# Token statistics: weighted sums of 128-row blocks as 32x32 pieces of diagonal weights

### Which function is being tuned?

```python
w = softmax(einsum('bnkd,do->bnko', blocks, w_proj_w)[..., 0] + w_proj_b[0], axis=-1)   # 16 weights of a token
wmean = einsum('bnk,bnkd->bnd', w, blocks)
diff = blocks - wmean[:, :, None, :]
wvar = einsum('bnk,bnkd->bnd', w, diff * diff)
wstd = sqrt(wvar + VAR_EPS)
bmax = blocks.max(axis=2)
stats = concatenate([wmean, wstd, bmax], axis=-1)
```

### What does the change do?

A 128x128 diagonal matrix is replaced by four 32x32 diagonal pieces, held one above the other in 128 partitions x 32 columns. VectorE writes all 16 weights of a tile in this form with one instruction, from a stack of four 32x32 unit matrices (`fold`), and ScalarE's `spread` is gone. TensorE multiplies each piece by 32 rows of the block on the 32x32 tile (row group r, column group c) of its array; column group c takes block 4q + c, so that each sum is left as four partial sums of four blocks, in four PSUM banks. That is 64 matmuls for 16. ScalarE copies the four banks to SBUF (`parts`), and four matmuls with `fold` add the partial sums across partitions (`folded`). The orders of work on ScalarE and TensorE are new, and `ps_sum` lies in the second half of the first bank.

```diff
+    T = 32
+    R = P // T
...
+        fold = sb("fold", [P, T])
+        diag = sb("diag", [P, XB, BLK, T])
+        part = sb("part", [P, 2, R, D])
...
-        ps_mean = [ctx.enter_context(nc.psum_tensor(f"ps_mean{b}", [P, 512], F32)) for b in range(2)]
-        ps_var = [ctx.enter_context(nc.psum_tensor(f"ps_var{b}", [P, 512], F32)) for b in range(2)]
+        ps_part = [[ctx.enter_context(nc.psum_tensor(f"ps_part{j}{r}", [P, 512], F32)) for r in range(R)] for j in range(2)]
+        ps_sum = [ps_part[j][0][:, D:2 * D] for j in range(2)]
...
-                wait(sp, var_ready, a.t - XB + 1)
+                wait(sp, part_ps[1], a.t - XB + 1)
...
+            dve.wait_ge(ident_steps, 2)
+            dve.tensor_reduce(out=fold[:, :], in_=K.ident[:, :].rearrange("p (r t) -> p t r", r=R), axis=AX, op=ALU.add).then_inc(fold_ready, 1)
+            dve.wait_ge(fold_ready, 1)
...
                 dve.wait_ge(exp_ready, a.t + 1)
-                wait(dve, diag_ready, a.t - 1)
+                wait(dve, part_ps[1], a.t - XB + 1)
                 chain.done(dve.reciprocal(rsum[:, a.b:a.b + 1], esum[:, a.b:a.b + 1]))
-                dve.tensor_scalar(out=w[:, a.b, :], in0=expw[:, a.b, :], scalar1=rsum[:, a.b:a.b + 1],
-                                  scalar2=None, op0=ALU.mult).then_inc(w_ready, 1)
+                dve.scalar_tensor_tensor(out=diag[:, a.k, :, :],
+                                         in0=fold[:, :].rearrange("p (a m) -> p a m", a=1).broadcast_to([P, BLK, T]),
+                                         scalar=rsum[:, a.b:a.b + 1],
+                                         in1=expw[:, a.b, :].rearrange("p (k a) -> p k a", a=1).broadcast_to([P, BLK, T]),
+                                         op0=ALU.mult, op1=ALU.mult).then_inc(diag_ready, 1)
                 maximum(a)
...
+            def parts(a, j):
+
+                act.wait_ge(part_ps[j], a.t + 1)
+                wait(act, (mean_ready, var_ready)[j], a.t)
+                for r in range(R):
+                    last = act.activation(part[:, j, r, :], ps_part[j][r][:, 0:D], ACT.Copy)
+                last.then_inc(part_read[j], 1)
+
             def means(a):
 
                 act.wait_ge(mean_ready, a.t + 1)
                 wait(act, diff_ready, a.t - 1)
-                act.activation(mean[:, a.b, :], ps_mean[a.b][:, 0:D], ACT.Copy).then_inc(mean_copied, 1)
-                act.activation(stats[:, ds(a.t * 3 * D, D)], ps_mean[a.b][:, 0:D], ACT.Copy)
-
-            def spread(a):
-
-                act.wait_ge(w_ready, a.t + 1)
-                wait(act, var_ready, a.t - XB + 1)
-                for k in range(BLK):
-                    last = act.activation(diag[:, a.k, k * P:(k + 1) * P], K.ident[:, :], ACT.Copy, scale=w[:, a.b, k:k + 1])
-                last.then_inc(diag_ready, 1)
...
             def step(a):
-                squares(a.at(-2))
                 weights(a)
-                means(a.at(-1))
-                spread(a)
-                variance(a.at(-3))
+                parts(a.at(-2), 1)
+                parts(a, 0)
+                means(a)
+                variance(a.at(-2))
+                squares(a.at(-1))
             weights(tile(0, XB))
-            spread(tile(0, XB))
+            parts(tile(0, XB), 0)
+            means(tile(0, XB))
             weights(tile(1, XB))
-            means(tile(0, XB))
-            spread(tile(1, XB))
+            parts(tile(1, XB), 0)
+            means(tile(1, XB))
             squares(tile(0, XB))
-            weights(tile(2, XB))
-            means(tile(1, XB))
-            spread(tile(2, XB))
-            over(act, 3, NT, step, per=XB)
-            squares(tile(NT - 2, XB))
-            means(tile(NT - 1, XB))
-            variance(tile(NT - 3, XB))
+            over(act, 2, NT, step, per=XB)
...
+            def weighted(a, j):
+
+                K.hold(pe)
+                for q in range(BLK // R):
+                    for r in range(R):
+                        for c in range(R):
+                            k, rows = q * R + c, slice(r * T, (r + 1) * T)
+                            last = pe.matmul(ps_part[j][r][c * T:(c + 1) * T, 0:D], diag[rows, a.k, k, :],
+                                             x[rows, a.k, k * D:(k + 1) * D], start=(q == 0), stop=(q == BLK // R - 1),
+                                             tile_position=(r * T, c * T))
+                last.then_inc(part_ps[j], 1)
+
+            def folded(a, j, ready):
+
+                pe.wait_ge(part_read[j], a.t + 1)
+                for r in range(R):
+                    last = pe.matmul(ps_sum[j][r * T:(r + 1) * T, :], fold[:, :], part[:, j, r, :], start=True, stop=True,
+                                     tile_position=(0, r * T))
+                last.then_inc(ready, 1)
+
             def mean(a):
                 pe.wait_ge(diag_ready, a.t + 1)
-                wait(pe, square_ready, a.t - 1)
-                for k in range(BLK):
-                    last = pe.matmul(ps_mean[a.b][:, 0:D], diag[:, a.k, k * P:(k + 1) * P], x[:, a.k, k * D:(k + 1) * D],
-                                     start=(k == 0), stop=(k == BLK - 1))
-                last.then_inc(mean_ready, 1)
+                wait(pe, mean_kept, a.t)
+                weighted(a, 0)
+
+            def mean_sum(a):
+                folded(a, 0, mean_ready)
 
             def variance(a):
                 pe.wait_ge(square_ready, a.t + 1)
-                wait(pe, var_copied, a.t - 1)
-                for k in range(BLK):
-                    last = pe.matmul(ps_var[a.b][:, 0:D], diag[:, a.k, k * P:(k + 1) * P], x[:, a.k, k * D:(k + 1) * D],
-                                     start=(k == 0), stop=(k == BLK - 1))
-                last.then_inc(var_ready, 1)
+                wait(pe, var_copied, a.t)
+                weighted(a, 1)
+
+            def variance_sum(a):
+                folded(a, 1, var_ready)
 
             def step(a):
                 mean(a)
+                variance_sum(a.at(-2))
+                mean_sum(a)
                 variance(a.at(-1))
             mean(tile(0, XB))
-            over(pe, 1, NT, step, per=XB)
+            mean_sum(tile(0, XB))
+            mean(tile(1, XB))
+            mean_sum(tile(1, XB))
+            variance(tile(0, XB))
+            over(pe, 2, NT, step, per=XB)
+            variance_sum(tile(NT - 2, XB))
             variance(tile(NT - 1, XB))
+            variance_sum(tile(NT - 1, XB))
```

More of the change, by code:

```diff
@@ L266, in stage_statistics @@
         x = sb("x", [P, XB, BLK * D])
-        diag = sb("diag", [P, XB, BLK * P])
+        fold = sb("fold", [P, T])
+        diag = sb("diag", [P, XB, BLK, T])
+        part = sb("part", [P, 2, R, D])
         wproj = sb("wproj", [P, D])
@@ L278, in stage_statistics @@
         rsum = sb("rsum", [P, 2])
-        w = sb("w", [P, 2, BLK])
-        ps_mean = [ctx.enter_context(nc.psum_tensor(f"ps_mean{b}", [P, 512], F32)) for b in range(2)]
-        ps_var = [ctx.enter_context(nc.psum_tensor(f"ps_var{b}", [P, 512], F32)) for b in range(2)]
+        ps_part = [[ctx.enter_context(nc.psum_tensor(f"ps_part{j}{r}", [P, 512], F32)) for r in range(R)] for j in range(2)]
+        ps_sum = [ps_part[j][0][:, D:2 * D] for j in range(2)]
         const_loaded = K.sem("t_const_loaded")
         ident_steps = K.sem("t_ident_steps")
+        fold_ready = K.sem("t_fold_ready")
         x_loaded = [K.sem(f"t_x_loaded{b}") for b in range(XB)]
@@ L287, in stage_statistics @@
         exp_ready = K.sem("t_exp_ready")
-        w_ready = K.sem("t_w_ready")
+        peak_ready = K.sem("t_peak_ready")
         max_ready = K.sem("t_max_ready")
         diag_ready = K.sem("t_diag_ready")
+        part_ps = [K.sem(f"t_part_ps{j}") for j in range(2)]
+        part_read = [K.sem(f"t_part_read{j}") for j in range(2)]
         mean_ready = K.sem("t_mean_ready")
         mean_copied = K.sem("t_mean_copied")
+        mean_kept = K.sem("t_mean_kept")
         diff_ready = K.sem("t_diff_ready")
-        peak_ready = K.sem("t_peak_ready")
         square_ready = K.sem("t_square_ready")
@@ L383, in _ @@
         def _(act):
-            act.wait_ge(ident_steps, 2)
             def weights(a):
@@ L394, in means @@
                 wait(act, diff_ready, a.t - 1)
-                act.activation(mean[:, a.b, :], ps_mean[a.b][:, 0:D], ACT.Copy).then_inc(mean_copied, 1)
-                act.activation(stats[:, ds(a.t * 3 * D, D)], ps_mean[a.b][:, 0:D], ACT.Copy)
-            def spread(a):
-                act.wait_ge(w_ready, a.t + 1)
-                wait(act, var_ready, a.t - XB + 1)
-                for k in range(BLK):
-                    last = act.activation(diag[:, a.k, k * P:(k + 1) * P], K.ident[:, :], ACT.Copy, scale=w[:, a.b, k:k + 1])
-                last.then_inc(diag_ready, 1)
+                act.activation(mean[:, a.b, :], ps_sum[0], ACT.Copy).then_inc(mean_copied, 1)
+                act.activation(stats[:, ds(a.t * 3 * D, D)], ps_sum[0], ACT.Copy).then_inc(mean_kept, 1)
             def squares(a):
```

(30 more changed lines are left out.)

### What did one profiled run look like?

How to read it: one execution, slowest core, us unless ns; L and a number is a source line. 1 busy time by engine, 2 the same in 40 slices (tenths; PEclk the granted TensorE clock), 3 DMA queues, 4 the chain that set the end, 5 groups by cost and what they waited for, 6 DMA issues and landing times. The chain is left out here.

```text
span 1702.6 us, 28795 instructions
## 1 busy us (share of the span) xinstructions
PE 1460.2 (86%) x9639; PEld 1167.6 (69%) x9639; DVE 1120.6 (66%) x2265; ACT 748.2 (44%) x1351; POOL 731.0 (43%) x433
## 2 busy tenths in 40 slices
PE   3998888889998877775888888898757999999996
PEld 2877777789997554452666666676745777777775
DVE  7999992766664378876787777778464343333345
ACT  3665655411102245652343434344253567666631
POOL 0000000243332059974535445453255766766735
PEclk9999999989996889887999999999858999999998
DMA  5333330000000213513000000000013555565514
GB/s 200 115 133 148 148 111 0 0 1 1 0 0 18 85 42 126 151 48 138 1 1 1 0 0 0 0 0 1 1 51 120 176 224 196 207 226 198 189 38 130
DMA packets 45988, 137.36 MB, mean 81 GB/s; under 512 B 7681, under 2 KB 28513, under 8 KB 39777
## 3 DMA queue, kind: packets, MB, share of 16 engines
q1 hardware_dynamic: 39536, 122.06, 19.8%
q0 software_dynamic: 3072, 8.39, 1.6%
q10 hardware_dynamic: 3312, 6.03, 0.9%
HBM read 118.05 MB, written 18.42 MB: 80 GB/s over the span
## 5 line engine op out<-in xcount | busy, mean ns | idle before, releaser
L2087 PE MATMUL g_u<-g_xg,w_b 128*128 128x256 bf16 x1518 | 171.9, 275 | 1.2 <-POOL w_b L1259 1.2
L2213 DVE TENSOR_TENSOR g_hf<-g_silu,g_u 128x256 f32<-128x256 f32 x186 | 76.0, 421 | 144.3 <-ACT g_silu L2167 144.0
L1653 POOL TENSOR_TENSOR b_fold<-b_feat 128x1024 f32<-128x1024 f32 x32 | 75.1, 2347 | 218.3 <-ACT b_feat L1693 218.3
L2087 PEld LDWEIGHTS g_u<-g_xg,w_b 128*128 128x128 bf16 x1518 | 147.7, 99 | 21.9 <-POOL w_b L1259 1.4
L2101 PE MATMUL g_d<-w_b,g_hb 128*128 128x256 bf16 x1116 | 162.5, 275 | 0.0
L444 PE MATMUL ps_mean<-x,diag 128*128 128x256 f32 x512 | 118.6, 391 | 46.1 <-ACT diag L403 46.1
L1767 PE MATMUL b_ps_f<-wb,b_xb 128*128 128x512 bf16 x576 | 138.6, 388 | 13.9 <-POOL b_xb L1665 11.9
L444 PEld LDWEIGHTS ps_mean<-x,diag 128*128 128x128 f32 x512 | 99.1, 196 | 64.9 <-ACT diag L403 45.9
L2101 PEld LDWEIGHTS g_d<-w_b,g_hb 128*128 128x128 bf16 x1116 | 94.5, 97 | 64.4 <-issue 39.2
L1418 POOL TENSOR_TENSOR h<-h,e_rnd 128x512 f32<-128x512 f32 x64 | 133.1, 2114 | 8.8 <-ACT e_rnd L1474 8.8
L1259 POOL TENSOR_TENSOR w_b<-w_f,w_b 128x2816 bf16<-128x2816 f32 x24 | 132.7, 5529 | 4.1 <-ACT w_b L1244 2.3
(11 more groups left out here) (232 smaller groups left out, 3313.8 us busy)
## 6 DMA issues: line engine op xcount, KB each, us to landing
w_f<-in_f_up SPq DMA_DIRECT2D x24, 1408.0 KB, 6.0
x<-in_x SPq DMA_DIRECT2D x16, 2048.0 KB, 7.5
w_f<-in_f_down SPq DMA_DIRECT2D x24, 640.0 KB, 6.8
e_grow<-gates SPq DMA_DIRECT2D x8, 1024.0 KB, 4.7
slots<-zero SPq DMA_DIRECT2D x1, 5888.0 KB, 18.3
g_xr<-slots SPq DMA_DIRECT2D x23, 256.0 KB, 6.6
expert_outputs<-g_y ACTq DMA_DIRECT2D x23, 256.0 KB, 2.0
e_wu_f<-in_f_up SPq DMA_DIRECT2D x8, 352.0 KB, 5.4
```

Of the source, the lines that this page charges most:

```text
L1653: pool.tensor_tensor(out=fold[:, j, :, :], in0=f[:, :, 0:half], in1=f[:, :, half:F1], op=ALU.add).then_inc(S["folded"], 1)
L2087: last = pe.matmul(ps_u[bank][:, half * SB:(half + 1) * SB], wb[:, slot, wh, w0:w0 + P], x(xh, kc), start=(i == 0), stop=(i == len(parts) ...
L2213: dve.tensor_tensor(out=hf[0:w, n.b, c, :], in0=silu[0:w, c % 2, :], in1=other, op=ALU.mult).then_inc(S["hf_ready"], 1)
```

### How fast was the old version?

| | us |
|---|---|
| median of 3 runs | 1699.77 (1699.54 to 1700.69) |
| the profiled execution's own time | 1704.36 |
| span of its trace | 1702.6 |
| TensorE busy in the span | 1460.2 (86%) |
| VectorE busy | 1120.6 (66%) |
| ScalarE busy | 748.2 (44%) |
| matmuls of the mean, line 444 | 118.6 |
| matmuls of the variance, line 452 | 113.2 |
| diagonal matrices on ScalarE, line 403 | 76.5 |

### What did the forecast say?

VectorE was taken as the limit: 7.4 us more work over 16 tiles, against 3 to 9 us regained, gave the same time or slightly more, 1705 us. The range was 1696 to 1955 us, with slow matmul pieces as the risk.

### Faster or slower?

The edit cost 1.4% of the run time.

The changed kernel took 1725.05 us, the median of four runs (1722.56 to 1730.15), beside 1700.23 us for the kernel before: 1.0143 times as long, 95% interval 1.0128 to 1.0157. The profiled execution took 1730.15 us, with a span of 1728.3 us. It is slower by 25 us, inside the range on record but 20 us above the time that was called likeliest.

What follows compares the result with a forecast made beforehand.

Steps and rivals of the forecast that it cites:

- the range on record: Whole kernel: the predicted time lies between 1696 and 1955 us.
- the time that was called likeliest: Whole kernel: the same time or slightly more, 1705 us; slower by over 0.2% had a chance of 0.65.
- The forecast's own sum: Whole stage: 7.4 us more on VectorE against 3 to 9 us regained, ending within a few us of before.
- VectorE sets the pace: Steady part: VectorE busy 38.77 of 40 us, a tile about 15.6 us; relieving ScalarE or TensorE shortens only start and end.
- VectorE's new instruction adds 0.46 us a tile: VectorE, each tile: 234 ns becomes about the 692 ns of a same-size maximum; 7.4 us over 16 tiles.
- The pieces run side by side: TensorE's packed sums: the 16 tiles must run side by side; otherwise up to some 600 us lost.
- no such 14 us: TensorE, each sum: 64 pieces take about 14 us if second records wait and block the queue; about 240 us more, chance 0.3.
- The 0.55 of chance that lay on slow pieces: TensorE's pieces: queue held 0.3, about 240 us; fully serial 0.1, some 600; roughly former 7 us a sum 0.15, 10 to 50.
- The start and the end give back 3 to 9 us: Mainly the stage's end: VectorE's 5.6 us wait goes, ScalarE's 7.1 us wait becomes packed sum and handovers; 3 to 9 us regained.
- the 5 to 9 us that the forecast gave it: Last variance: packed sum 2 to 6 us, plus four copies, four folding matmuls and their handovers, about 3 us.
- The sum had no term for instructions: TensorE's loop: the forecast counted VectorE work, end waits and matmul execution; it gave no size for fetching instructions.

### Why was the prediction right in direction and range, and 20 us short?

The main cause of the loss is TensorE's instruction supply. The packed form needs 64 matmuls and 64 weight loads for each 16, and the loop of four tiles no longer stays with the engine: the instruction queue moved 0.07 MB in this stage before and 0.61 MB after, about as much as with the loop written out (0.56 MB). At each of the two jumps back TensorE stood still for 6.8 us (3.04 and 3.78, then 3.25 and 3.52). With its loop written out, and nothing else changed, the kernel took 1710.21 us instead of 1725.05: 15 of the 25 us.

A jump of a shorter loop is cheap. The kernel before jumped back after the same tiles, in a loop with about a quarter of the records (64 matmul records a tile, now 272). There the first mean of a turn started after 1.73 us of waiting, and after 1.40 to 1.49 us at the other tiles of the loop, each time until ScalarE's diagonal matrices were there. So a jump took at most 1.73 us and lost at most 0.3:

```profile
144.99 7.17 PE L444 MATMUL ps_mean<-x,diag 128*128 128x256 f32 x32 [1.73 <-ACT diag L403]
...
191.53 7.17 PE L444 MATMUL ps_mean<-x,diag 128*128 128x256 f32 x32 [1.49 <-ACT diag L403]
...
207.34 7.17 PE L444 MATMUL ps_mean<-x,diag 128*128 128x256 f32 x32 [1.73 <-ACT diag L403]
```

The forecast's own sum, 7.4 us more on VectorE less 3 to 9 us regained, gives 1698 to 1704 us; the 1705 us called likeliest lies just above it. Its steps, one by one:

- *VectorE sets the pace, so less work on TensorE and ScalarE shortens no tile.* Right. VectorE was busy 38.77 of 40 us before. With 76.5 us of diagonal matrices gone from ScalarE no tile became shorter: away from the jumps a tile went from 15.56 to 16.18 us. When VectorE's new instruction was done twice, it went to 16.84 us, and the kernel took 1733.48 us, 8.4 more.
- *VectorE's new instruction adds 0.46 us a tile, 7.4 us in all.* Right in size: 752 ns for 234 ns, 0.52 us a tile, 8.3 us in all. With the loop written out 8 to 10 us of the loss stay. In its trace most of the 8.3 us is paid back by shorter waits (VectorE waits 0.3 us for the last mean, before 5.6): the last deviations start 3.0 us later than before. The last variance is copied 8.1 us later; the other 5.1 us come from the order at the end, told below.
- *The pieces run side by side, or the kernel loses 240 us or more.* They do. At a granted clock of 1.00 the 128 records of a sum take 2.74 us, one every 21 ns, where 32 records of the whole array took 7.07 us; at 0.50 they take 4.5 to 5.5 us. (1.00 is the higher of TensorE's two clock levels, 2.4 GHz, 0.50 the lower, 1.2 GHz.) The Trainium skill, "TensorE: Matmul & The Clock Gate", Part 3, says that matmuls on different tiles of the array overlap while they start in program order; the trace agrees with the overlap, by these 2.74 us for 128 records of 371 to 398 ns each. The forecast feared that the second record of a float32 piece holds up the queue; no such 14 us are seen. The 0.55 of chance that lay on slow pieces was misplaced, and it is what stretched the range far enough to hold the result. That 1725 us lies inside is luck: none of these slow pieces came.
- *The start and the end give back 3 to 9 us.* This step failed by size and sign. VectorE's wait for the last mean did shrink, from 5.6 to 2.3 us. But from the start of the last deviations to the last copy it takes 23.9 us instead of 15.4. Of these 8.5 us, 7.2 are a wait that the forecast didn't have: ScalarE now squares the last tile after it has copied the variance of the tile before, 7.2 us after the deviations are there, where it squared at once before. The packed sum itself, with its copies, folding matmuls and handovers, ends 8.7 us after the squares (before 7.3 us), inside the 5 to 9 us that the forecast gave it. With the loop written out, squaring first moved the squares 6.6 us forward and the end of the kernel by 1.4 us only, which the spread of the runs doesn't tell from nothing, because TensorE's order and its low clock held the last sum.
- *The sum had no term for instructions.* This is the step that failed most. It counted what TensorE executes and not what it has to fetch. The stalls then reached VectorE, which the forecast took to be busy all the time, by way of the new order on ScalarE: partial sums, mean and squares come before the next exponential. That is read from the timeline; no run changed this order alone. So TensorE idles for 6.8 us, ScalarE waits 10.97 us, and VectorE loses 5.7 us at one jump and 7.2 at the other.

Why a jump costs 6.8 us was split by giving out the load of x later. The load had been released by the very sum that ends the loop's turn. With the DMA engines nearly idle the first stall stayed at 3.3 to 4.0 us, and the second fell from about 3.6 to 0.8 us; the kernel took 1714.79 us. So of 6.8 us at each jump, 4.1 and 4.8 us are the jump's own (two stalls together), and the 2 MB of x beside it adds 2.7 and 1.9 us. In the time the load counts for more, 10 of the 15 us, because VectorE has slack for most of the shorter wait: its waits for the exponential fell from 13.7 to 2.7 us. The Trainium skill, "Runtime: NRT & Kernel Launch", Instruction fetch mechanics, says that a taken branch whose target lies outside the window of two pages held just then must wait until the page is fetched; for the long loop the trace agrees, with 3.3 to 4.0 us. The same section of the Trainium skill calls the cost of passing from one 16 KiB block to the next mostly hidden: here that holds at 0.8 us after the first stall where no load runs, and not beside a load of x, where the kernel with no jump still stood 4.1 us once. An estimate by that section of the Trainium skill, which also gives TensorE room for 128 KiB (131 KB): 0.56 MB for 16 tiles is 35 KB a tile and 140 KB for the loop of four, just too much. No run here tried a loop of a size between this one and that of the kernel before, so that this room is the limit is only argued.

The lower clock of TensorE (0.67 instead of 1.00 between 60 and 220 us, a mean over both levels, with TensorE busy 88.7 of these 160 us instead of 147.2) is not the main cause: it stayed at 0.71 when the loop was written out and 15 us came back. It does lengthen the last sums: the same 128 records took 4.07 us at 0.60 and 5.52 us at 0.50. With the loop written out the end still takes 20.5 us instead of 15.4, and its trace puts these 5.1 us on the wait of the last squares, 6.2 us: the sum with its copies and folding ends 6.3 us after the squares there, sooner than the former 7.3 us.

### What carries over to other kernels?

When a change multiplies an engine's instructions inside a loop, look at the instruction queue and at idle time marked "issue" just behind the loop's jump; both can cost more than the work that was saved. A transfer released by the last instruction of a turn meets the fetch that follows the jump: here giving it out one sum later won 10 us, and writing the loop out 15 us. Before making an engine faster, see who sets the pace; here it was VectorE, and the change added to its work.

### What was not expected of the hardware?

128 records of 32x32 float32 pieces, at 371 to 398 ns each, passed in 2.74 us at a granted clock of 1.00, about one every 21 ns. The jump back of a large loop cost 3.3 to 4.0 us on TensorE with the DMA engines at a share of 0.02 or less, where the jump of the former loop, with a quarter of the records, took at most 1.73 us and lost at most 0.3. The second stall behind such a jump took 0.8 us without and 3.5 to 3.8 us with a 2 MB load beside it.
